# Transposed self-attention q and k from stationary weight chunks, and y's products ahead of hot's transpositions

## The chip, the cores and the metric

One core of one Trainium2 chip runs the whole kernel. The metric is the device time of one execution in microseconds (us), as the median of several runs; lower is better.

## The reference

One Perceiver layer over 32 batch rows of 64 latents, width 128, all in float32. Cut to what matters:

```python
x = x + xattn(layernorm(x), ctx)      # 16 heads of 64, 1601 context rows, clip to +-11, softmax
x = x + attn(layernorm(x))            # self-attention over the 64 latents
x = x + ffn(layernorm(x))             # 8 experts of 32 hidden, one picked per row

def attn(h):                          # 16 query heads, 4 key and value heads, 64 wide
    q, k, v = h @ Wq, h @ Wk, h @ Wv
    q, k = rope(q), rope(k)           # even' = even*cos - odd*sin, odd' = even*sin + odd*cos
    s = where(causal, q @ k.T / 8, -1e30)
    return softmax(s) @ v @ Wo        # each key head serves 4 query heads
```

## The kernel before

The work goes over 16 pairs of batch rows (128 latent rows, the partition count). Iteration p is written as 26 slots (`STEPS`), 13 context tiles for each of the two batch rows. In each slot TensorE makes the scores of one tile (`scores`) and, three slots behind (`LAG`), the weighed sum of an earlier one (`weigh_lagging`). Both are three passes over high and low halves, two products 512 wide each, and all of them are recorded on L1379. In a slot ScalarE takes the exp (L900) and the high half `p_hi` (L777), and VectorE clips (L1249) and makes the low half `p_lo` (L982). TensorE's weigh waits for `p_lo`; the scores of a slot wait for an exp two slots back.

Around this run, written out by hand slot by slot in `back`, `front` and the preparation of the next pair, three other stages: while pair p is at its cross-attention, pair p-1 is in its front half (cross-attention output y, layernorm, self-attention projections and similarities), pair p-2 in its back half (self-attention values, output product, experts), and the context of pair p+1 is normalised, transposed (L1455) and split. Iteration 0 has no front, iteration 1 no back, and the last (p = 15) prepares nothing. A tail after the loop finishes the last two pairs. Each engine executes its own list strictly in order and waits on semaphores. All side products go through two PSUM banks, `bank_a` and `bank_b`, whose users take turns in an order given by the tables `A_FRONT`, `B_FRONT` and so on (`use_a`, `use_b`).

What the change touches:

- Slot 10: `back` gives the products hot (three bf16 transpositions of the picked expert's mask into `bank_b`, L1665 and L1667), which wait for `hot_ready` and for the bank's earlier use, drained by VectorE's q_lo (L1033). Then `front` gives y (16 products into `bank_a`, L1580), which waits for GpSimd's division of the cross-attention output and for the Gelu of slot 9 (L840, L841) to have drained the bank. VectorE uses hot's result first and then y's, in slot 11.
- Slots 13 and 14: q in two products 512 wide (L1588, L1590) and k in one of 256 (L1593), with the transposed hidden state `h_t` stationary. The rows of latents stand on the partitions. ScalarE copies them to `qk`.
- Slots 15 to 17: the rotation of 20 heads, on even and odd elements at stride 2. GpSimd makes even*sin and odd*cos (L676, L677) and their sum (L682), VectorE the other two products and the difference (L1188, L1190, L1193).
- Slots 18 and 19: ten transpositions of the rotated rows (L1606, L1611) through both banks; ScalarE copies them into `q_t` (L875, L878) and, block-diagonally, `k_diag` (L884).
- Slot 20: eight products of q and keys (L1620), all 128 rows high, half of `k_diag` being zero. In slots 21 to 25 VectorE and ScalarE make the softmax, in slots 0 and 1 of the next iteration TensorE transposes it (L1631).
- Tail: the same for the last pair, with its own banks (L1717 transpositions, L1728 similarities).

A float32 product shows as two weight loads and two matmuls in the profile, a transposition as one of each.

Of the kernel before, what the change touches and what calls it, by code (L numbers as in the profile page):

```python
# [23 lines left out]
HEADS, HEAD_DIM = 16, 64  # L24
INNER = HEADS * HEAD_DIM
KV_HEADS = 4
# [22 lines left out]
CONSTS = [("ident", 128), ("cos", HEAD_DIM // 2), ("sin", HEAD_DIM // 2), ("mask", TOKENS), ("rank", EXPERTS)]  # L49
# [13 lines left out]
A_FRONT = [(10, "y"), (12, "h1t"), (13, "q0"), (14, "k"), (15, "v"), (18, "tr0"), (19, "tr2"), (20, "s0")]  # L63
B_FRONT = [(13, "q1"), (18, "tr1"), (20, "s1")]
# [67 lines left out]
def perceiver_kernel(nc, x, ctx_in, consts, kept, project, values, small, bo, b2, out):  # L132
# [10 lines left out]
    with stack:  # L143
# [191 lines left out]
        rope = [shared[:, i * QK * HALF_D:(i + 1) * QK * HALF_D].rearrange("p (h d) -> p h d", h=QK) for i in range(4)]  # L335
# [6 lines left out]

        q_t = share("av_t").rearrange("p (b c n) -> p b c n", b=2, c=CHUNKS)
# [52 lines left out]
        rope_odd_ready = sem("rope_odd_ready")  # L396
        max_ready = sem("max_ready")
# [87 lines left out]
        last_tr = sem("last_tr")  # L485
        last_q_t, last_k_diag = sem("last_q_t"), sem("last_k_diag")
# [10 lines left out]
        h1t_bank, q0_bank, k_bank, q1_bank, v_bank, q0t_bank = y_banks  # L497
        kt_bank, q1t_bank = h1t_bank, q0_bank
        s_banks = [k_bank, q1_bank]
        pt_banks = [[bank_a[:, :], bank_b[:, :]], [v_bank, s_banks[1]]]  # L500
        pv14_banks = [bank_a[:, :], bank_b[:, :]]
        pv15_banks = [[kt_bank, q0t_bank], [q1t_bank, s_banks[0]]]
        wo15_bank, xht15_bank, ul15_bank, hot15_bank, w215_bank = v_bank, q0t_bank, kt_bank, s_banks[1], bank_a[:, :]
# [4 lines left out]
        q_t15 = expo[2][:, :].rearrange("p (b c n) -> p b c n", b=2, c=CHUNKS)  # L508
# [3 lines left out]
        rotated = M[:, :, :].rearrange("p h n -> p (h n)")[:, 0:QK * HEAD_DIM].rearrange("p (h d) -> p h d", h=QK)  # L512
        rotated_row = rotated.rearrange("p h d -> p (h d)")
        rope_q0 = ctx[0][:, 0:8, :].rearrange("p t n -> p (t n)").rearrange("p (k h d) -> p k h d", k=4, h=8)
        rope_k = ctx[0][:, 8:12, :].rearrange("p t n -> p (t n)").rearrange("p (k h d) -> p k h d", k=4, h=KV_HEADS)
        rope_q1 = ctx[1][:, 0:8, :].rearrange("p t n -> p (t n)").rearrange("p (k h d) -> p k h d", k=4, h=8)

        def even_odd(row):
            pairs_of = row.rearrange("p h (d two) -> p h d two", two=2)
            return pairs_of[:, :, :, 0], pairs_of[:, :, :, 1]  # L520

        def angles(heads):
            return [const(name).unsqueeze(1).broadcast_to([128, heads, HALF_D]) for name in ("cos", "sin")]
# [40 lines left out]
        with nc.Block() as block:  # L564
# [78 lines left out]
            def _(pool):  # L643
# [69 lines left out]
                def tail():  # L713
# [13 lines left out]
                    for h0, heads, scratch, ready, step in ((HEADS, KV_HEADS, rope_k, last_k_row, 0), (8, 8, rope_q1, last_q1_row, 3)):  # L727
                        pool.wait_ge(ready, 1)
                        even, odd = even_odd(qk[:, h0:h0 + heads, :])
                        cos, sin = angles(heads)  # L730
# [3 lines left out]
                        nc.gpsimd.tensor_tensor(even_odd(rotated[:, h0:h0 + heads, :])[1], scratch[:, 2], scratch[:, 3],  # L734
                                                ALU.add).then_inc(last_rope_pool, 1)
# [11 lines left out]
            def _(act):  # L747
# [8 lines left out]
                def high_t(it, name, B, b, r):  # L756
                    ps, filled, _, count = bank(it, name)
                    act.wait_ge(filled, count)
                    if since(B, 1):
# [3 lines left out]
                                   ps[:, 0:n * 128].rearrange("p (t n) -> p t n", t=n)).then_inc(xt_hi_ready, 1)  # L763

# [37 lines left out]
                def side(it, i):  # L802
# [50 lines left out]
                    if it.front and i == 14:  # L853
                        act.wait_ge(a_filled, it.a("q0"))
                        nc.scalar.copy(qk_row[:, 0:512], bank_a[:, :]).then_inc(a_drained, 1)
                        act.wait_ge(b_filled, it.b("q1"))
                        nc.scalar.copy(qk_row[:, 512:1024], bank_b[:, :]).then_inc(b_drained, 1)
                    if it.front and i == 15:
                        act.wait_ge(a_filled, it.a("k"))
                        nc.scalar.copy(qk_row[:, INNER:], bank_a[:, 0:KV_HEADS * HEAD_DIM]).then_inc(a_drained, 1)  # L860
# [11 lines left out]
                    if it.front and i == 19:  # L872
                        by_row = q_t[:, :, :, :].rearrange("p b c n -> p c b n")
                        act.wait_ge(a_filled, it.a("tr0"))
                        nc.scalar.copy(by_row[:, 0:4, :, :],  # L875
                                       bank_a[:, :].rearrange("p (c b n) -> p c b n", c=4, b=2)).then_inc(a_drained, 1)
                        act.wait_ge(b_filled, it.b("tr1"))
                        nc.scalar.copy(by_row[:, 4:8, :, :],  # L878
                                       bank_b[:, :].rearrange("p (c b n) -> p c b n", c=4, b=2)).then_inc(b_drained, 1)
# [30 lines left out]
                def tail():  # L910
# [19 lines left out]
                    nc.scalar.copy(qk_row[:, INNER:], k_bank[:, 0:KV_HEADS * HEAD_DIM]).then_inc(last_k_row, 1)  # L930
                    act.wait_ge(last_q1, 1)
                    nc.scalar.copy(qk_row[:, 512:1024], q1_bank).then_inc(last_q1_row, 1)
# [6 lines left out]
                    by_row = q_t15.rearrange("p b c n -> p c b n")  # L939
                    act.wait_ge(last_tr, 1)  # L940
                    nc.scalar.copy(by_row[:, 0:4, :, :], q0t_bank.rearrange("p (c b n) -> p c b n", c=4, b=2)).then_inc(last_q_t, 1)
                    act.wait_ge(last_tr, 2)
                    for half in range(2):
                        on = slice(64 * half, 64 * half + 64)
                        last = nc.scalar.copy(k_diag[on, :, :, on],
                                              kt_bank[on, 0:256].rearrange("p (k b n) -> p b k n", k=2, b=2))
                    last.then_inc(last_k_diag, 1)
                    act.wait_ge(last_tr, 3)
# [919 lines left out]
```

## Time and profile before

| | |
|---|---|
| time, median of 3 runs (lowest to highest) | 1589.78 us (1589.63 to 1591.85) |
| time of the profiled execution | 1592.08 us |
| its span, first to last instruction | 1590.3 us |
| mean granted clock of TensorE | 0.995 |
| TensorE, VectorE, ScalarE, GpSimd busy | 98%, 86%, 72%, 46% |
| chain that ended last, by engine | TensorE 62%, VectorE 24%, ScalarE 8%, issue 5% |

Times are us from the start of the span. PE is TensorE, PEld its weight loads (they overlap the products), DVE VectorE, ACT ScalarE, POOL GpSimd. A row names the engine, the line, the operation, output <- inputs, and how many instructions are merged in it; what stands in square brackets is the idle time ahead of the instruction and what ended it. "Issue" is time in which the profile shows nothing that was waited for. Products are pipelined, so a busy TensorE is not TensorE at its peak.

### The profile page before, as it was taken

Reading aid. Unit: us, or ns where it says so; the run is one execution under the profiler, and the core shown is the slowest. Engines: PE = TensorE matmul, PEld = TensorE weight load, DVE = VectorE, ACT = ScalarE, POOL = GpSimd, SP = SyncE. Lnnn points to the kernel's source line nnn. Section 1 sums busy time; section 2 is a strip of 40 time slices with the busy share of each in tenths; the row PEclk is TensorE's granted clock in tenths of the full one; section 3 lists DMA queues with packets and bytes.
Section 4 is the critical chain, followed back from the end, with each engine's and each line's share of the span. In section 5 each row is a group of like instructions: output and inputs, shape, how many; then the busy total and the mean of one; then the engine's idle time right before and its main releaser. Section 6 shows DMA issues by size and latency. Waiting matters only on the chain.

```text
span 1590.3 us, 22932 instructions
## 1 busy us (share of the span) xinstructions
PE 1553.9 (98%) x7926; PEld 1264.5 (80%) x7926; DVE 1366.2 (86%) x2617; ACT 1145.4 (72%) x1482; POOL 730.9 (46%) x708
## 2 busy tenths in 40 slices
PE   7999999999999999999999999999999999999996
PEld 6877788887878878787887878878888788878875
DVE  6888998979889798997979989798897989988784
ACT  5676777777777776777767777777777767777762
POOL 4554633555534554444546434555344545434212
PEclk9999999999999999999999999999999999999997
DMA  3111110011110011110111110111110111000000
GB/s 127 59 38 35 38 35 20 21 36 39 35 40 29 8 39 37 38 35 2 38 37 38 35 39 2 37 38 35 40 35 3 38 37 39 35 11 8 17 1 4
DMA packets 21109, 50.72 MB, mean 32 GB/s; under 512 B 4185, under 2 KB 12674, under 8 KB 20610
## 3 DMA queue, kind: packets, MB, share of 16 engines
q1 hardware_dynamic: 20994, 49.25, 9.4%
q8 instruction: 64, 1.05, 0.3%
q14 instruction: 51, 0.42, 0.1%
HBM read 47.95 MB, written 1.17 MB: 31 GB/s over the span
## 4 chain that ended last, share of the span: by engine, by line
PE 62%; DVE 24%; ACT 8%; issue 5%; DMA 0%; POOL 0%; ACTq 0%; POOLq 0%; DVEq 0%
PE out_ps L1379 22%; PE score_ps L1379 22%; DVE p_lo L982 9%; DVE expo L1249 4%; PE bank_a L1580 4%; ACT p_hi L777 2%; PE bank_b L1455 2%; PE bank_a L1649 2%; DVE xh_lo L1007 2%; DVE xt_lo L1001 1%; PE bank_b L1567 1%; DVE q_lo L1033 1%; ACT L900 1%; ACT L840 1%; DVE att L1210 1%
## 5 line engine op out<-in xcount | busy, mean ns | idle before, releaser
L900 ACT ACTIVATE expo<-score_ps 128x1024 f32<-128x1024 f32 (+1 forms) x416 | 427.8, 1028 | 269.0 <-PE score_ps L1379 266.9
L982 DVE TENSOR_TENSOR p_lo<-expo,p_hi 128x1024 fp32r<-128x1024 f32 (+1 forms) x416 | 543.8, 1307 | 12.5 <-ACT p_hi L777 12.1
L777 ACT CAST p_hi<-expo 128x1024 fp32r<-128x1024 f32 (+1 forms) x416 | 434.2, 1044 | 42.1 <-PE out_ps L1379 20.3
L1249 DVE TENSOR_SCALAR expo<-expo 128x1024 f32<-128x1024 f32 (+1 forms) x416 | 332.7, 800 | 92.1 <-ACT expo L900 91.9
L290 POOL TENSOR_SCALAR ctx<-ctx,neg_mean,rstd 128x127 f32<-128x127 f32 (+1 forms) x416 | 344.1, 840 | 3.7
L1379 PE MATMUL score_ps<-q_hi,xt_hi 128*128 128x512 f32 x830 | 292.9, 434 | 0.0
L1379 PE MATMUL out_ps<-p_hi,xh_hi 128*128 128x512 f32 (+1 forms) x832 | 264.9, 399 | 7.0 <-DVE p_lo L982 4.9
L1379 PE MATMUL score_ps<-q_lo,xt_hi 128*128 128x512 f32 x830 | 259.0, 393 | 0.0
L1379 PE MATMUL out_ps<-p_lo,xh_hi 128*128 128x512 f32 (+1 forms) x832 | 258.2, 391 | 0.0
L1379 PE MATMUL score_ps<-q_hi,xt_lo 128*128 128x512 f32 x830 | 257.8, 392 | 0.0
L1379 PE MATMUL out_ps<-p_hi,xh_lo 128*128 128x512 f32 (+1 forms) x832 | 257.5, 391 | 0.0
L659 POOL TENSOR_TENSOR o_t<-o_t,shared 128x512 f32<-128x512 f32 x60 | 105.2, 1772 | 201.2 <-DMA shared<-recip_row 201.2
L1379 PEld LDWEIGHTS out_ps<-p_hi,xh_hi 128*128 128x128 f32 (+1 forms) x832 | 150.7, 188 | 51.6 <-DVE p_lo L982 19.3
L1379 PEld LDWEIGHTS out_ps<-p_lo,xh_hi 128*128 128x128 f32 (+1 forms) x832 | 156.2, 188 | 35.2
L1379 PEld LDWEIGHTS score_ps<-q_hi,xt_lo 128*128 128x128 f32 x830 | 152.5, 184 | 39.3
L1379 PEld LDWEIGHTS out_ps<-p_hi,xh_lo 128*128 128x128 f32 (+1 forms) x832 | 156.2, 188 | 34.6
L1379 PEld LDWEIGHTS score_ps<-q_lo,xt_hi 128*128 128x128 f32 x830 | 152.6, 184 | 39.1
L1379 PEld LDWEIGHTS score_ps<-q_hi,xt_hi 128*128 128x128 f32 x830 | 132.7, 187 | 19.7 <-issue 7.2
L647 POOL TENSOR_TENSOR t_rstd<-t_ve,neg_half 128x1 f32<-128x1 f32 x32 | 22.6, 706 | 208.8 <-DVE t_ve L1018 208.8
L299 POOL TENSOR_TENSOR rstd<-var_eps,neg_half 128x13 f32<-128x13 f32 (+1 forms) x32 | 90.5, 2827 | 38.2 <-DVE var_eps L268 38.1
L676 POOL TENSOR_TENSOR shared<-qk,consts_sb 128x640 f32<-128x640 f32 x15 | 24.6, 1638 | 160.0 <-ACT qk L860 160.0
L255 DVE BATCH_NORM_STATS2 stats<-ctx 128x6 f32<-128x128 f32 (+1 forms) x416 | 92.8, 274 | 1.4 <-DMA ctx<-in_ctx 1.4
(333 smaller groups left out, 1889.2 us busy)
## 6 DMA issues: line engine op xcount, KB each, us to landing
ctx<-in_ctx SPq DMA_DIRECT2D x32, 768.0 KB
shared<-recip_row SPq DMA_DIRECT2D x30, 512.0 KB, 3.6
kept_sb<-in_kept SPq DMA_DIRECT2D x1, 1412.0 KB, 5.8
shared<-in_project SPq DMA_DIRECT2D x1, 1090.0 KB, 5.1
ctx<-in_ctx SPq DMA_DIRECT2D x32, 32.5 KB
xq<-in_x SPq DMA_DIRECT2D x16, 64.0 KB, 4.3
kept_sb<-in_values SPq DMA_DIRECT2D x1, 1024.0 KB, 9.1
res<-in_x SPq DMA_DIRECT2D x16, 64.0 KB, 3.8
```

The costliest lines, as they stand in the source:

```text
L255: last = nc.vector.bn_stats(stats[0:m, t, :], ctx[b][0:m, t, :])
L290: last = nc.gpsimd.tensor_scalar(ctx[b][0:m, t, 1:DIM], ctx[b][0:m, t, 1:DIM], neg_mean[0:m, t:t + 1], rstd[0:m, t:t + 1], ALU.add, ALU.mult)
L299: nc.gpsimd.tensor_tensor(rstd[:, at:TILES], var_eps[:, at:TILES], neg_half[:, at:TILES], ALU.pow).then_inc(rstd_ready, 1)
L659: nc.gpsimd.tensor_tensor(o, o, factors[:, h:h + HEADS // 2, :], ALU.mult).then_inc(o_ready, 1)
L777: nc.scalar.copy(p_hi[i % P_BUFFERS][0:m, :], e_buffer(parity, i)[0:m, :]).then_inc(p_hi_ready, 1)
L900: nc.scalar.activation(e_buffer(it.parity, i)[0:m, :], score_ps[i % 2][0:m, :], ACT.Exp).then_inc(exp_ready, 1)
L982: nc.vector.tensor_tensor(p_lo[k][0:m, :], e_buffer(parity, i)[0:m, :], p_hi[k][0:m, :].bitcast(f32), ALU.subtract).then_inc(p_lo_ready, 1)
L1007: nc.vector.tensor_tensor(xh_lo[b][:, :, :], ctx[b][:, :, :], xh_hi[b][:, :, :].bitcast(f32), ALU.subtract).then_inc(xh_lo_ready, 1)
L1249: nc.vector.tensor_scalar(e, e, float(np.exp(-CLIP)), float(np.exp(CLIP)), ALU.max, ALU.min).then_inc(clipped, 1)
L1379: last = nc.tensor.matmul(ps[:, 512 * bank:512 * bank + 512], lhs, rhs[bank], start=begins, stop=ends)
L1455: last = nc.tensor.transpose(ps[:, k * 128:(k + 1) * 128], ctx[b][:, t, :], ident)
L1580: last = nc.tensor.matmul(bank_a[:, 0:DIM], o_t[:, h, :], N[:, h, 0:DIM], start=(h == 0), stop=(h == HEADS - 1))
```

## The change

The self-attention's q and k are made transposed at once: each chunk of 128 weight columns is the stationary operand and `h_t` the moving one. The weight columns are reordered on the host so that a chunk holds, for all four key groups, the even or the odd elements of one query head (32 per group). Heads' elements then stand on the partitions and latents in the free dimension, the rotation works on two contiguous halves, and the ten transpositions and the copies into `q_t` go. Keys are spread into `k_diag` by four ScalarE copies (32 partitions each) in slot 19, behind the rotations. A similarity is now the sum of an even and an odd product, and each product is 64 rows high: 16 products, the two halves of the partitions in turn, into `bank_a` and `bank_b`. The tables of cos and sin are 64 columns wide rather than 32. In slot 10 the order of y and hot on TensorE is turned round. The tail is changed in the same way, with other banks.

```diff
-A_FRONT = [(10, "y"), (12, "h1t"), (13, "q0"), (14, "k"), (15, "v"), (18, "tr0"), (19, "tr2"), (20, "s0")]
-B_FRONT = [(13, "q1"), (18, "tr1"), (20, "s1")]
+A_FRONT = [(10, "y"), (12, "h1t"), (13, "q0"), (14, "k"), (15, "v"), (20, "s0")]
+B_FRONT = [(13, "q1"), (20, "s1")]
...
         def rotations():
-            pairs_of = qk[:, :, :].rearrange("p h (d two) -> p h d two", two=2)
-            cos = const("cos").unsqueeze(1).broadcast_to([128, QK, HALF_D])
-            sin = const("sin").unsqueeze(1).broadcast_to([128, QK, HALF_D])
-            return pairs_of[:, :, :, 0], pairs_of[:, :, :, 1], cos, sin
+            both = [flat_qk[:, 640 * two:640 * two + 640].rearrange("p (c n) -> p c n", n=TOKENS) for two in range(2)]
+            return (*both, *(const(name).unsqueeze(1).broadcast_to([128, 10, TOKENS]) for name in ("cos", "sin")))
...
+                def spread_keys(rows_of):
+                    for k in range(KV_HEADS):
+                        on, at = slice(32 * k, 32 * k + 32), TOKENS * (k % 2)
+                        last = nc.scalar.copy(k_diag[on, :, :, at:at + TOKENS],
+                                              rows_of[on, :, :, 4, :])
+                    return last
...
                     if it.front and i == 19:
-                        by_row = q_t[:, :, :, :].rearrange("p b c n -> p c b n")
-                        act.wait_ge(a_filled, it.a("tr0"))
-                        nc.scalar.copy(by_row[:, 0:4, :, :],
-                                       bank_a[:, :].rearrange("p (c b n) -> p c b n", c=4, b=2)).then_inc(a_drained, 1)
...
-                    if it.front and i == 20:
-                        act.wait_ge(a_filled, it.a("tr2"))
-                        for half in range(2):
-                            on = slice(64 * half, 64 * half + 64)
-                            last = nc.scalar.copy(k_diag[on, :, :, on],
-                                                  bank_a[on, 0:256].rearrange("p (k b n) -> p b k n", k=2, b=2))
-                        last.then_inc(a_drained, 1)
+                        act.wait_ge(rope_even_ready, r + 1)
+                        act.wait_ge(rope_odd_ready, r + 1)
+                        spread_keys(qk_by_parity).then_inc(k_diag_ready, 1)
...
+                        if it.front and i == 10:
+                            front(it, i, r)
                         if it.back:
                             back(it, i, s)
-                        if it.front:
+                        if it.front and i != 10:
                             front(it, i, r)
...
+                def transposed(ps, w, which):
+                    for n, c in enumerate(which):
+                        last = nc.tensor.matmul(ps[:, n * 128:(n + 1) * 128], w[:, c * 128:(c + 1) * 128], h_t[0][:, :], start=True, stop=True)
+                    return last
+
+                def similarities(q, banks, begins, filled):
+                    for c in range(2):
+                        for b in range(2):
+                            for two in range(2):
+                                for part in range(2):
+                                    on = slice(64 * part, 64 * part + 64)
+                                    ends = two == 1 if begins else (two == 1 and c == 1 and b == 1)
+                                    last = nc.tensor.matmul(banks[part][:, (2 * c + b) * 128:(2 * c + b + 1) * 128],
+                                                            q[on, two, b, 2 * c:2 * c + 2, :].rearrange("p c n -> p (c n)"),
+                                                            k_diag[on, two, b, :], start=begins and two == 0, stop=ends)
+                                    if c == 1 and b == 1 and two == 1:
+                                        last.then_inc(filled[part], 1)
...
                     if i == 13:
                         use_a(it, "q0")
-                        nc.tensor.matmul(bank_a[:, :], h_t[0][:, :], wq[:, 0:512], start=True, stop=True).then_inc(a_filled, 1)
+                        transposed(bank_a, wq, range(0, 4)).then_inc(a_filled, 1)
                         use_b(it, "q1")
-                        nc.tensor.matmul(bank_b[:, :], h_t[0][:, :], wq[:, 512:1024], start=True, stop=True).then_inc(b_filled, 1)
+                        transposed(bank_b, wq, range(4, 8)).then_inc(b_filled, 1)
...
-                    if i == 18:
-                        pe.wait_ge(rope_even_ready, r + 1)
-                        pe.wait_ge(rope_odd_ready, r + 1)
...
                     if i == 20:
                         use_b(it, "s1")
                         use_a(it, "s0")
...
+                        pe.wait_ge(k_diag_ready, r + 1)
+                        similarities(qk_by_parity, (bank_a, bank_b), True, (a_filled, b_filled))
...
+                    for part in range(2):
+                        masked(part)
                     pe.wait_ge(last_k_diag, 1)
-                    similarities(0)
                     pe.wait_ge(last_rope_dve, 12)
                     pe.wait_ge(last_rope_pool, 6)
...
+                    similarities(rotated, s_banks, False, (last_s, last_s))
```

## Rows read from the trace of the kernel before

**Rows 1.** The page, parts 1 and 4: busy time, the chain's shares.
```profile
PE 1553.9 (98%) x7926; PEld 1264.5 (80%) x7926; DVE 1366.2 (86%) x2617; ACT 1145.4 (72%) x1482; POOL 730.9 (46%) x708
PE 62%; DVE 24%; ACT 8%; issue 5%; DMA 0%; POOL 0%; ACTq 0%; POOLq 0%; DVEq 0%
```

**Rows 2.** The chain in order of time, 526 to 625: start, duration, piece.
```profile
546.95 1.40 PE out_ps L1379 x6
...
550.57 0.59 ACT xt_hi L762
...
551.19 0.69 DVE xt_lo L1001
...
588.22 0.66 PE bank_b L1631 x4
...
622.02 0.28 PE bank_b L1665 x2
```

**Rows 3.** Windows: stretch, length, busy PE, PEld, DVE, ACT, POOL; clock, DMA.
```profile
647.00:684.50 37.50, 37.08 (x185) 29.55 (x183) 36.86 (x63) 28.70 (x35) 20.80 (x18) 1.00 0.12 40
...
1510.00:1535.00 25.00, 25.00 (x125) 21.02 (x124) 21.61 (x23) 18.15 (x23) 2.94 (x2) 1.00 0.00 1
```

**Rows 4.** VectorE's waits, 647.5 to 684.6: total, times, longest.
```profile
DVE xt_lo L1001 <- ACT xt_hi L762: 0.2, 1, 0.2
DVE q_lo L1033 <- ACT q_hi L846: 0.2, 1, 0.2
```

**Rows 5.** The chain in order of time, 1488 to 1590, last iteration.
```profile
1501.22 0.86 PE bank_a L1588 x2
...
1505.70 0.43 PE bank_a L1593 x2
...
1517.97 0.44 PE bank_a L1606 x4
...
1521.60 0.22 PE bank_a L1611 x2
...
1524.59 0.89 PE bank_a L1620 x8
```

**Rows 6.** Timeline of TensorE, products 64 rows high: start, duration, instruction.
```profile
12.97 0.34 PE L1486 MATMUL out_ps<-o_t 64*128 64x128 f32 x1 [0.77 <-DVE o_t L1081]
...
14.75 0.27 PE L1486 MATMUL score_ps<-o_t 64*128 64x128 f32 x1
...
38.30 0.61 PE L1379 MATMUL out_ps<-p_hi,xh_lo 128*128 128x512 f32 x2
...
41.39 0.62 PE L1379 MATMUL score_ps<-q_lo,xt_hi 128*128 128x512 f32 x2
```

**Rows 7.** Timeline of TensorE's weight loads, slot 10 of two iterations.
```profile
622.01 0.11 PEld L1665 LDWEIGHTS bank_b<-ident,hot 128*128 128x128 bf16 x2 [0.61 <-DVE q_lo L1033]
...
1487.58 0.12 PEld L1665 LDWEIGHTS bank_b<-ident,hot 128*128 128x128 bf16 x2 [0.26 <-issue]
```

**Rows 8.** Timeline of ScalarE, GpSimd and VectorE, slots 9, 19 and 17.
```profile
617.12 0.36 ACT L841 ACTIVATE shared<-bank_a,b1c 128x128 f32<-128x128 f32 x1
...
659.59 0.74 ACT L884 COPY k_diag<-bank_a 64x256 f32<-64x256 f32 x2
...
650.23 1.89 POOL L682 TENSOR_TENSOR qk<-shared 128x640 f32<-128x640 f32 x1 [4.11 <-DVE shared L1188]
...
651.20 2.00 DVE L982 TENSOR_TENSOR p_lo<-expo,p_hi 128x1024 fp32r<-128x1024 f32 x1
```

**Rows 9.** Groups of GpSimd instructions: busy, mean ns, idle before.
```profile
L723 POOL TENSOR_TENSOR expo<-expo 128x128 f32<-128x128 f32 x5 | 2.3, 454 | 2.9 <-ACT expo L916 2.5
...
L732 POOL TENSOR_TENSOR ctx<-qk,consts_sb 128x128 f32<-128x128 f32 x1 | 0.5, 458 | 0.0
```

**Rows 10.** Timeline of VectorE in the tail.
```profile
1560.44 0.99 DVE L1287 TENSOR_TENSOR M<-ctx 128x256 f32<-128x256 f32 x1
...
1565.42 0.69 DVE L1336 TENSOR_REDUCE att_max<-score_ps 128x8 f32<-128x512 f32 x1 [0.85 <-PE score_ps L1728]
1566.14 0.69 DVE L1338 TENSOR_TENSOR att<-score_ps,att_max 128x512 f32<-128x512 f32 x1
```

More of the change, by code:

```diff
@@ L46 @@
 SUMMED = DIM + 1
-CONSTS = [("ident", 128), ("cos", HEAD_DIM // 2), ("sin", HEAD_DIM // 2), ("mask", TOKENS), ("rank", EXPERTS)]
+CONSTS = [("ident", 128), ("cos", TOKENS), ("sin", TOKENS), ("mask", TOKENS), ("rank", EXPERTS)]
 KEPT = [("wq_attn", INNER), ("wk_attn", KV_HEADS * HEAD_DIM), ("wv_attn", KV_HEADS * HEAD_DIM), ("wo2", CHUNKS * DIM), ("w2", 2 * DIM), ("wg", EXPERTS)]
@@ L511, in perceiver_kernel, with by_parity, from_bank, angles @@
         y_recip = expo[3][:, 7 * DIM:7 * DIM + HEADS]
[L512 to L523, printed above, removed]
+        def by_parity(row):
+            return row.rearrange("p (two b c n) -> p two b c n", two=2, b=2, n=TOKENS)
+        def from_bank(ps):
+            return ps.rearrange("p (two c b n) -> p two b c n", two=2, b=2, n=TOKENS)
+        qk_by_parity = by_parity(flat_qk)
+        rotated = by_parity(M[:, :, :].rearrange("p h n -> p (h n)")[:, 0:QK * HEAD_DIM])
+        rope_q0 = ctx[0][:, 0:8, :].rearrange("p t n -> p (t n)").rearrange("p (k b c n) -> p k b c n", k=4, b=2, n=TOKENS)
+        rope_k = ctx[0][:, 8:12, :].rearrange("p t n -> p (t n)").rearrange("p (k b c n) -> p k b c n", k=4, b=2, n=TOKENS)
+        rope_q1 = ctx[1][:, 0:8, :].rearrange("p t n -> p (t n)").rearrange("p (k b c n) -> p k b c n", k=4, b=2, n=TOKENS)
+        def angles(chunks):
+            return [const(name).unsqueeze(1).unsqueeze(1).broadcast_to([128, 2, chunks, TOKENS]) for name in ("cos", "sin")]
         def e_buffer(parity, i):
@@ L938, in tail @@
                     last.then_inc(last_v_diag, 1)
[L939 to L948, printed above, removed]
-                    nc.scalar.copy(by_row[:, 4:8, :, :], q1t_bank.rearrange("p (c b n) -> p c b n", c=4, b=2)).then_inc(last_q_t, 1)
+                    act.wait_ge(last_rope_dve, 9)
+                    act.wait_ge(last_rope_pool, 3)
+                    spread_keys(rotated).then_inc(last_k_diag, 1)
                     for part in range(2):
@@ L1279, in add_wo, with rope_even @@
                     row_stats(1, res[s % 2], 4 * LAST + 2 * k, 1.0 + EPS, EPS * EPS)
-                def rope_even(ps, h0, heads, scratch, step):
-                    even, odd = even_odd(ps.rearrange("p (h d) -> p h d", h=heads))
-                    cos, sin = angles(heads)
+                def rope_even(ps, of, scratch, step):
+                    n = of.stop - of.start
+                    even, odd = from_bank(ps)[:, 0], from_bank(ps)[:, 1]
+                    cos, sin = angles(n)
                     nc.vector.tensor_tensor(scratch[:, 0], even, cos, ALU.mult).then_inc(last_rope_dve, 1)
@@ L1723, in masked @@
                                          start=True, stop=False)
-                    def similarities(part):
-                        for c in range(2):
-                            for b in range(2):
-                                last = nc.tensor.matmul(s_banks[part][:, (2 * c + b) * 128:(2 * c + b + 1) * 128],
-                                                        q_t15[:, b, 4 * part + 2 * c:4 * part + 2 * c + 2, :].rearrange("p c n -> p (c n)"),
-                                                        k_diag[:, b, part, :], start=False, stop=(c == 1 and b == 1))
-                        last.then_inc(last_s, 1)
                     end = Iteration(PAIRS, 0)
```

103 lines of the change are left out of this document (33 added, 70 removed).

## The prediction

> **What bounds the kernel now.** I read the page first: busy shares and shares of the chain [rows 1]. TensorE is busy 98% of the span and is 62% of the chain, VectorE 86% and 24%. Read alone, that says that work taken from TensorE comes back in full. The chain in order of time, over one of the iterations that repeat, says something narrower [rows 2]: TensorE is the path up to slot 15 (the piece at 546.95), ScalarE hands over to VectorE (550.57), and TensorE is the path again from 588.22, where in slot 1 of the next iteration it had waited for VectorE's scaled probabilities. At 622.02 it starts slot 10 late.
>
> What VectorE does between those two hand-overs is in the windows [rows 3] and its waits [rows 4]: 36.86 us busy of 37.50, and 0.2 us twice for ScalarE, the first at the hand-over itself. VectorE executes in order, so between slots 16 and 0 it is a full belt: TensorE may run ahead of it but cannot shorten it. The changed slots 18 to 20 lie under this belt; slots 10, 13 and 14 lie where TensorE sets the time. In the last iteration (p = 15), which prepares no next pair, the belt is thinner and TensorE is busy 25.00 of 25.00 us [rows 3], so there the changed slots do count.
>
> **The change part by part.** *Removed on TensorE:* in slot 18 two groups of four transpositions at 0.44 us, in slot 19 two at 0.22 [rows 5]: 1.10 us per iteration, for the 15 iterations with a front half.
>
> *Projections, slots 13 and 14.* q0 and q1 cost 0.86 us each as one product 512 wide, k 0.43 [rows 5]. As four chunks each they are 8 instructions (a float32 product is two passes). The dearest like row is L1620, x8 in 0.89, so 0.111 us an instruction: 16 of them are 1.78 against 1.72, and k's four 0.44 against 0.43. That is +0.07 us on TensorE, in a stretch where it counts.
>
> *Similarities, slot 20.* Before: 16 instructions, 2 x 0.89 = 1.78 us [rows 5]. After: 32 instructions of 64 rows, halves of the array in turn. The start-up products L1486 do just that: 16 pairs start between 12.97 and 14.75, 0.112 us a pair, so 1.80 us [rows 6]. Entering and leaving 64-row work has a price too: 16 such instructions of one half (L1517) lie between the pair of 38.30 and that of 41.39, which is 3.09 less two pairs of 0.46 (six products of rows 2 take about 1.40), so 2.17 against 1.78 for 16 of full height. I add that 0.39: 2.19 us, +0.41. The bounds are 1.78 (pairs overlap, no price of entry) and 32 x 0.111 + 0.39 = 3.94 (no overlap); I take the row of the same form.
>
> The Trainium skill (TensorE: Matmul & The Clock Gate, LDWEIGHTS) speaks against this part: a weight load takes its columns over 1.2 GHz whatever its rows, 107 ns for 128, so that 32 loads in line would be 3.4 us, an estimate from that page; the paired rows at 12.97 to 14.75 do not agree, and what it would do to the time is the second rival below.
>
> So TensorE's slots 18 to 20 get 1.10 - 0.41 = 0.69 us lighter. In iterations 1 to 14 I count nothing for it: the belt hides it. If that cover were absent it would be worth 14 x 0.69 = 9.7 us.
>
> *y ahead of hot, slot 10.* hot's first weight load stood 0.61 us behind VectorE's q_lo (which frees the bank), where in the last iteration, with no such bank use ahead, the same load stood 0.26 us for nothing but issue [rows 7]. The difference, 0.35 us, is a stall at the head of the queue with y's 32 instructions behind it. y needs bank_a drained by the Gelu of slot 9, which starts at 617.12 and takes 0.36 [rows 8], over 4 us ahead of slot 10; so y starts at once and the bank is free long before hot comes. The gain is 0.35 in iterations 2 to 14; iteration 1 has no hot and the last no stall. What becomes late is hot, by y's 32 x 0.111 = 3.6 us. VectorE waits for it in slot 11 ahead of y's residual, so the expert mask is made behind the wait rather than before it. That is a copy and a product of small tiles, while VectorE's next exp waits for scores that TensorE issues after both. I cost this at nothing; the cover is VectorE's wait for y, which it has today too.
>
> *ScalarE.* Two 512-wide copies of rotated q go; keys are spread by four copies rather than two. Two take 0.74 us [rows 8], four about 1.5. They stand in slot 19 ahead of that slot's exp and wait there for the rotations instead of TensorE waiting in slot 18. ScalarE is not the belt; nothing is counted.
>
> *Rotations.* Same element counts on VectorE and GpSimd, halves now in contiguous runs. GpSimd's 128 x 128 ops took 458 ns with stride 2 (L732) and 454 without (L723) [rows 9]: stride has no price there, so no change; below that, a gain of some tenths, is not excluded.
>
> *Constants.* cos and sin double, 64 more columns, in a load at the start that the chain does not show: nothing.
>
> *Tail.* Transpositions and q copies go, so the similarities need only VectorE's last rotation (from 1560.44, 0.99 us, ends 1561.43) [rows 10]. 1.80 us of pairs and some 0.15 to the signal bring both banks at about 1563.4. Max and subtraction take VectorE 1.41 us a bank (1565.42 to 1566.14 plus 0.69), so it is through at 1566.2 rather than 1566.83: 0.6 us. Longer idleness of TensorE there may move its clock; I allow 1.5 us either way.
>
> **Sum.** 13 x (0.35 - 0.07) = 3.6; iteration 1: -0.1; last iteration: 0.69 - 0.07, less about 0.1 of waiting for VectorE's weights, 0.5; tail 0.6. Together 4.6 us. The profiled execution took 1592.1 us, which gives 1587.5; it lies 2.3 above the median of the runs, 1589.8, so the median to expect is 1585.2.
>
> **Rivals.**
> *TensorE's relief arrives in full.* For it: the 98% and the 62%. Against it: a belt with no gap. Then each of iterations 2 to 14 gives 0.35 - 0.07 + 0.69 = 0.97, so 12.6; iteration 1 gives 0.6, the end 1.1: 14.3 us, 1575.5.
>
> *The halves do not overlap*, so that part of the change doesn't do what it says. Similarities take 3.94 us, 2.16 more than before. Under the belt TensorE is then 1.06 us heavier per iteration, about what it has spare there (it also waited in slot 18); iterations up to 14 keep their 3.5. The last pays 1.10 - 0.07 - 2.16 = -1.1, and the tail turns from +0.6 to -1.2. Left over is 1.2 us: 1588.6, no change. For it: the skill's rule; against it: the paired row, in another place and without accumulation over two products.
>
> *The belt gets longer: slower.* Place: VectorE's p_lo at 651.20, which takes 2.00 us because GpSimd's addition of the odd half (650.23, 1.89 us) holds it [rows 8]; that is the only collision of the rotations on the belt. The Trainium skill states such a lock for two-input VectorE operations against GpSimd (SBUF — State Buffer, SBUF: two separate sides); the trace agrees, since p_lo ends 1.1 us after 652.12. If the new layout made this addition longer by x, the belt grows by x fourteen times. It eats the gain at x = 0.33 and makes the kernel slower by 0.2% at x = 0.56. At 2.55 us, x = 0.66, it costs 9.2: 1594.4. Against it: stride 2 becomes stride 1.
>
> **How the numbers follow.** Chances: forecast 0.58, full relief 0.16, no overlap 0.16, longer belt 0.10. 0.2% is 3.2 us, about what a measurement here can tell from none. The forecast's own range is 1582 to 1588 (stall gain 0.2 to 0.5 each, tail 1.5 either way), so about 0.14 of its 0.58 falls within 0.2%. Faster: 0.44 + 0.16 = 0.60. Same: 0.14 and 0.14 of the no-overlap case, 0.28. Slower: the belt and the rest, 0.12. The range 1574.5 to 1591 takes in the full relief and the no-overlap case and leaves out the longer belt and anything beyond the full relief.
>
> **What would show it.** Right: slot 10 starts with y with no wait ahead; the belt again some 36.9 us busy of 37.5; TensorE with new waits for p_lo and for the scaled probabilities between slots 18 and 1, adding up to about what was taken away; 32 similarity instructions at about 0.056 us each; the iterations shorter by about 0.3 us and no more. Wrong: VectorE's belt shorter, or gaps in it, with iterations shorter by 1 us; similarities near 4 us; hot's late arrival seen as idle VectorE in slot 11 with the next scores late.

## The result, and the profile after

The changed kernel takes 1586.3 us (median of 20 runs, 1585.2 to 1588.2), the kernel before 1590.2 (20 runs, 1588.9 to 1591.9): ratio 0.9975, interval 0.9969 to 0.9982, so 3.9 us or 0.25% faster. The profiled execution took 1585.5 us. In the lines below the weighing products are L1369, y L1592, hot L1658 and L1660, the transposed projections L1568, the similarities L1579, p_lo L971 and the spread of k L767.

The page first, parts 1 and 4:
```profile
PE 1541.9 (97%) x8246; PEld 1266.4 (80%) x8246; DVE 1365.8 (86%) x2617; ACT 1144.7 (72%) x1483; POOL 743.9 (47%) x708
PE 66%; DVE 26%; issue 3%; ACT 3%; DMA 0%; POOL 0%; ACTq 0%; POOLq 0%; DVEq 0%
```
Against [rows 1], TensorE lost 12.0 us of busy time, three times what the median lost. The two windows that answer to [rows 3] show where that lies:
```profile
549.75:587.25 37.50, 36.50 (x191) 28.47 (x190) 36.80 (x64) 28.55 (x36) 20.89 (x18) 1.00 0.12 40
1507.00:1532.00 25.00, 25.00 (x133) 20.32 (x132) 21.77 (x23) 18.54 (x24) 2.54 (x2) 1.00 0.00 1
```
Between slots 16 and 0 VectorE is as full as it was (36.80 of 37.50 us, 36.86 before) and TensorE 0.58 us emptier. What TensorE does with that shows in the waits of its weight loads over one whole iteration, from y to y, first before, then after (total, times, longest):
```profile
PEld out_ps L1379 <- DVE p_lo L982: 1.2, 3, 0.7
PEld bank_b L1665 <- DVE q_lo L1033: 0.6, 1, 0.6
...
PEld bank_b L1631 <- DVE att L1048: 0.5, 1, 0.5
PEld bank_b L1606 <- DVE xt_lo L1001: 0.4, 1, 0.4
PEld bank_a L1606 <- DVE qk L1193: 0.4, 1, 0.4
```
```profile
PEld out_ps L1369 <- DVE p_lo L971: 2.8, 5, 0.9
PEld bank_b L1624 <- DVE att L1037: 0.5, 1, 0.5
PEld bank_a L1579 <- issue: 0.4, 1, 0.4
```
The 0.6 us ahead of hot is gone, and so are the two waits of the transpositions (L1606); the wait for p_lo has grown by 1.6 us.

The timelines of TensorE and VectorE around slot 10 (start, duration, instruction, wait):
```profile
524.07 0.62 PE L1369 MATMUL out_ps<-p_hi,xh_lo 128*128 128x512 f32 x2
524.52 3.73 PE L1592 MATMUL bank_a<-N,o_t 128*128 128x128 f32 x32
528.09 0.28 PE L1658 MATMUL bank_b<-ident,hot 128*128 128x128 bf16 x2
...
528.57 0.28 DVE L1158 COPY hot_t<-bank_b 8x128 f32<-8x128 f32 x1 [0.69 <-PE bank_b L1660]
...
529.10 0.27 DVE L1169 TENSOR_TENSOR res<-bank_a,res 128x128 f32<-128x128 f32 x1
...
531.21 0.82 DVE L1238 TENSOR_SCALAR expo<-expo 128x1024 f32<-128x1024 f32 x1 [0.98 <-ACT expo L895]
```
y follows the weighing without a gap, and hot follows y. VectorE waits 0.69 us for hot, then finds y ready, and still waits 0.98 us for slot 11's exp: hot's lateness costs nothing.

The similarities, and the engines that feed them:
```profile
563.14 0.61 PE L1369 MATMUL out_ps<-p_hi,xh_lo 128*128 128x512 f32 x2
563.68 0.37 PE L1579 MATMUL bank_a<-k_diag,qk 64*128 64x128 f32 x1
563.69 0.37 PE L1579 MATMUL bank_b<-k_diag,qk 64*128 64x128 f32 x1
...
565.46 0.27 PE L1579 MATMUL bank_a<-k_diag,qk 64*128 64x128 f32 x1
565.47 0.27 PE L1579 MATMUL bank_b<-k_diag,qk 64*128 64x128 f32 x1
565.67 0.50 PE L1369 MATMUL score_ps<-q_hi,xt_hi 128*128 128x512 f32 x1
...
552.80 1.89 POOL L680 TENSOR_TENSOR qk<-shared 128x640 f32<-128x640 f32 x1 [4.17 <-DVE shared L1177]
...
553.78 2.00 DVE L971 TENSOR_TENSOR p_lo<-expo,p_hi 128x1024 fp32r<-128x1024 f32 x1
...
558.97 1.64 ACT L767 COPY k_diag<-qk 32x256 f32<-32x256 f32 x4
```
Sixteen pairs start 0.11 us apart. GpSimd's addition and the p_lo that it holds take what they took in [rows 8].

**A table by slot.** One row per step, from the start of a slot's last weighing product (out_ps<-p_hi,xh_lo) to that of the next slot; medians over nine iterations of each profile, in us. A wait in row 18-19 is thus one of slot 19's weighing. Of the 26 steps, those left out move by no more than 0.02 in any column, except 15-16 and 17-18, which e5, e6 and e11 move by 0.12 at most, the one up and the other down. The columns after the second are the experiments, by their numbers.
```
slot   before after   e1    e2    e3    e4    e5    e6    e7    e8   e11
 0- 1   3.92  3.91  3.92  3.91  3.67  3.92  3.65  3.65  3.66  3.91  3.65
10-11   7.16  6.80  6.79  7.16  7.15  6.79  7.16  6.79  6.80  6.79  6.79
13-14   4.48  4.54  4.48  4.54  4.48  4.54  4.48  4.54  4.54  4.54  4.54
14-15   3.63  3.66  3.63  3.67  3.63  3.66  3.63  3.66  3.66  3.66  3.66
18-19   4.16  3.53  4.15  3.52  4.17  3.53  4.17  3.53  3.53  3.52  2.72
19-20   2.98  2.75  2.98  2.73  2.98  2.72  2.99  2.73  2.73  2.73  3.59
20-21   4.52  4.93  4.52  4.93  4.52  4.93  4.52  4.93  6.39  4.04  4.97
21-22   2.72  3.06  2.72  3.10  2.72  2.72  2.72  2.72  2.72  3.98  2.72
23-24   4.20  4.33  4.21  4.33  3.65  3.85  3.64  3.65  3.64  4.31  3.65
all 26 96.30 96.08 95.96 96.42 95.52 95.22 95.49 94.72 96.20 96.05 94.81
```
The first two columns are the result: -0.36 in slot 10, +0.09 at the projections, -0.86 at the removed transpositions, +0.41 at the similarities, and then +0.34 and +0.13 of waits for p_lo (in the weighing of slots 22 and 24). From slot 18 to 24 the sum is +0.02: the whole relief is given back by the time slot 24 weighs.

### The profile page after: what moved, and what is told of

It is laid out like the page before. It is cut to its first block, busy times and chain, and to the rows that moved or that the text cites. A ratio compares the mean times of both kernels' runs of the same rounds, so it can differ in the third digit from the quotient of the medians.

```text
span 1583.7 us, 23572 instructions
## 1 busy us (share of the span) xinstructions
PE 1541.9 (97%) x8246; PEld 1266.4 (80%) x8246; DVE 1365.8 (86%) x2617; ACT 1144.7 (72%) x1483; POOL 743.9 (47%) x708
## 4 chain that ended last, share of the span: by engine, by line
PE 66%; DVE 26%; issue 3%; ACT 3%; DMA 0%; POOL 0%; ACTq 0%; POOLq 0%; DVEq 0%
PE out_ps L1369 25%; PE score_ps L1369 24%; DVE p_lo L971 10%; DVE expo L1238 4%; PE bank_a L1592 3%; DVE xh_lo L996 2%; PE bank_b L1445 2%; PE bank_b L1559 2%; PE bank_a L1642 2%; DVE xt_lo L990 1%; PE bank_a L1568 1%; DVE att L1199 1%; DVE att L1191 1%; DVE att_max L1197 1%; DVE mean_var L263 1%
## 5 line engine op out<-in xcount | busy, mean ns | idle before, releaser
L971 DVE TENSOR_TENSOR p_lo<-expo,p_hi 128x1024 fp32r<-128x1024 f32 (+1 forms) x416 | 540.9, 1300 | 12.7 <-ACT p_hi L783 12.3
L290 POOL TENSOR_SCALAR ctx<-ctx,neg_mean,rstd 128x127 f32<-128x127 f32 (+1 forms) x416 | 357.3, 873 | 3.7
L1369 PE MATMUL score_ps<-q_hi,xt_hi 128*128 128x512 f32 x830 | 285.8, 425 | 0.0
L1369 PE MATMUL out_ps<-p_hi,xh_hi 128*128 128x512 f32 (+1 forms) x832 | 268.0, 403 | 17.0 <-DVE p_lo L971 14.1
L1369 PE MATMUL score_ps<-q_lo,xt_hi 128*128 128x512 f32 x830 | 259.1, 393 | 0.0
L1369 PE MATMUL out_ps<-p_lo,xh_hi 128*128 128x512 f32 (+1 forms) x832 | 258.2, 391 | 0.0
L1369 PE MATMUL out_ps<-p_hi,xh_lo 128*128 128x512 f32 (+1 forms) x832 | 257.6, 391 | 0.0
L1369 PE MATMUL score_ps<-q_hi,xt_lo 128*128 128x512 f32 x830 | 257.6, 391 | 0.0
L1369 PEld LDWEIGHTS out_ps<-p_hi,xh_hi 128*128 128x128 f32 (+1 forms) x832 | 148.3, 188 | 71.9 <-DVE p_lo L971 41.8
L657 POOL TENSOR_TENSOR o_t<-o_t,shared 128x512 f32<-128x512 f32 x60 | 105.5, 1779 | 202.9 <-DMA shared<-recip_row 202.9
L1369 PEld LDWEIGHTS out_ps<-p_lo,xh_hi 128*128 128x128 f32 (+1 forms) x832 | 156.2, 188 | 35.0
L1369 PEld LDWEIGHTS score_ps<-q_hi,xt_lo 128*128 128x128 f32 x830 | 152.5, 184 | 39.4
L1369 PEld LDWEIGHTS out_ps<-p_hi,xh_lo 128*128 128x128 f32 (+1 forms) x832 | 156.2, 188 | 34.6
L1369 PEld LDWEIGHTS score_ps<-q_lo,xt_hi 128*128 128x128 f32 x830 | 152.6, 184 | 38.9
L1369 PEld LDWEIGHTS score_ps<-q_hi,xt_hi 128*128 128x128 f32 x830 | 133.6, 187 | 17.7
L674 POOL TENSOR_TENSOR shared<-qk,consts_sb 128x640 f32<-128x640 f32 x15 | 24.3, 1619 | 143.8 <-ACT qk L866 143.8
```

The lines of the kernel that those rows point to most:

```text
L290: last = nc.gpsimd.tensor_scalar(ctx[b][0:m, t, 1:DIM], ctx[b][0:m, t, 1:DIM], neg_mean[0:m, t:t + 1], rstd[0:m, t:t + 1], ALU.add, ALU.mult)
L657: nc.gpsimd.tensor_tensor(o, o, factors[:, h:h + HEADS // 2, :], ALU.mult).then_inc(o_ready, 1)
L971: nc.vector.tensor_tensor(p_lo[k][0:m, :], e_buffer(parity, i)[0:m, :], p_hi[k][0:m, :].bitcast(f32), ALU.subtract).then_inc(p_lo_ready, 1)
L1369: last = nc.tensor.matmul(ps[:, 512 * bank:512 * bank + 512], lhs, rhs[bank], start=begins, stop=ends)
```

## Experiments

Ratios are to the kernel before, run in turn on the same chip.

| kernel | median us | ratio | interval |
|---|---|---|---|
| e1 swap alone | 1585.4 | 0.9965 | 0.9953 to 0.9977 |
| e2 transposed q and k alone | 1591.5 | 1.0008 | 0.9999 to 1.0016 |
| e3 row sums moved, on before | 1580.0 | 0.9933 | 0.9921 to 0.9945 |
| e4 the same, on the changed kernel | 1573.4 | 0.9895 | 0.9882 to 0.9908 |
| e5 row sums and aggregation moved, on before | 1578.4 | 0.9928 | 0.9916 to 0.9941 |
| e6 the same, on the changed kernel | 1567.3 | 0.9859 | 0.9845 to 0.9872 |
| e7 halves one after the other | 1589.7 | 0.9999 | 0.9990 to 1.0008 |
| e8 half of the similarities | 1584.6 | 0.9969 | 0.9958 to 0.9981 |
| e11 e6 with the rotation later | 1568.0 | 0.9852 | 0.9835 to 0.9868 |

**The two parts, each alone.** e1 is the kernel before with
```diff
+if it.front and i == 10:
+    front(it, i, r)
 if it.back:
     back(it, i, s)
-if it.front:
+if it.front and i != 10:
     front(it, i, r)
```
and e2 is the changed kernel without these lines.

> Kernel before with one edit: in slot 10 y's products are issued in front of hot's. My theory (the stall of 0.35 us behind the wait for hot is all that the swap takes away, in 13 iterations, and nothing in slots 16 to 0 gives it back): 4.5 us faster than before, ratio 0.9972; the path from slot 7 to slot 8 of the next weighing 0.35 us shorter; the chain through VectorE from slot 16 to slot 0 still 37.0 us. Rival (the swap only shifts hot, whose lateness VectorE gives back in slots 10 to 12): within 0.2%.

> Changed kernel with y's products put back behind hot's in slot 10; everything of the transposed q and k stays. My theory (TensorE's relief of 0.69 us per iteration lies under VectorE's row of work from slot 16 to slot 0, the projections cost 0.08 us more in each of 13 iterations, the last iteration and the tail give back about 1 us): within 1 us of before, ratio 0.9994 to 1.0006. Rival (the relief counts in every iteration): 8 to 9 us faster, ratio 0.9945.

The swap alone gives 5.6 us by its ratio, and 4.6 over the iterations (from slot 10's last weighing product in iteration 1 to that in the last, 1345.7 before and 1341.1 in e1), where 4.5 was forecast; the rest of the 5.6 lies outside them, where the clock also plays a part (below). The transposed q and k alone cost 1.3 (the interval reaches from -0.2 to 2.5). Together that is 4.3, which agrees with the 3.9 of the whole. In e2 the wait of hot is back:
```profile
PEld bank_b L1656 <- DVE q_lo L1022: 0.6, 1, 0.6
```
Both rivals fall. The first theory holds in e1. In e2 it holds in kind, as the relief does not count, but the iterations lose 2.1 us where 1.0 was reckoned, and the ratio of 1.0008 is just outside the 0.9994 to 1.0006 that it named. All of the gain in the iterations is the swap's; the other part is 0.12 us per iteration on the wrong side, 0.09 of it the projections.

**Lightening VectorE, on both kernels.** In e3 and e4
```diff
-STATS1 = {12: (0, 2), 13: (2, 5), 14: (5, 8), 18: (8, 10), 19: (10, 13)}
+STATS1 = {12: (0, 3), 13: (3, 6), 14: (6, 9), 15: (9, 13)}
```
and in e5 and e6
```diff
-STATS1 = {12: (0, 2), 13: (2, 5), 14: (5, 8), 18: (8, 10), 19: (10, 13)}
+STATS1 = {11: (0, 3), 12: (3, 6), 13: (6, 9), 14: (9, 13)}
-AGGR0, AGGR1 = 8, 20
+AGGR0, AGGR1 = 8, 15
```

> Kernel before, VectorE's five row sums of slots 18 and 19 moved into slots 12 to 15, where VectorE is idle for a third of the time: VectorE's row of work between slots 16 and 0 loses 5 x 0.27 = 1.37 us. If VectorE's row alone set that stretch, 1.37 x 14 = 19 us faster. My theory: TensorE is busy for 37.08 of the 37.50 us of that stretch, so it takes over as the bound after at most 0.42 us: 2 to 6 us faster (ratio 0.996 to 0.999). If TensorE alone sets the stretch: same time.

> The same move of five row sums in the changed kernel. My theory: here TensorE is busy for 36.50 of the 37.50 us, so 0.7 to 1.0 us per iteration of the relief comes out once VectorE's row is shorter: 9 to 14 us faster than the changed kernel, 13 to 18 us faster than before (ratio 0.989 to 0.992), and clearly more than the same move gives on the kernel before. Rival (TensorE's relief lies elsewhere or was eaten by the 64-row products): the gain is the same as the move has on the kernel before.

e3 contradicts what I expected of it. The kernel before was 10.7 us faster, 0.78 us per iteration, although its TensorE had only 0.42 us without work in 37.50. "Busy" there was not "needed": the Trainium skill (Perfetto Trace Analysis, Identifying the Most-Contended Engine) says that the busy share of matmuls is not a good measure of how close a kernel is to its limit, because they are pipelined, and this trace agrees. The move took 0.93 us from VectorE, not 1.37: the five row sums overlap each other, and stand 0.34 and 0.59 us from what follows them. VectorE's chain from the start of xt_lo in slot 16 to the start of the last scaled probabilities in slot 0 went from 36.29 to 35.43 us in e3 and from 36.31 to 35.50 in e4 (medians of nine iterations). e4 gained hardly more than e3 (0.86 against 0.78 per iteration), so at this point the rival was the better one: VectorE still set the time in e4. That e4's ratio lies in the range of its theory is no proof of it: VectorE's relief was worth more on both kernels than I had allowed. The waits over one iteration, e3 and then e4, say what comes next:
```profile
PEld bank_b L1665 <- DVE q_lo L1033: 0.6, 1, 0.6
...
PEld out_ps L1379 <- DVE p_lo L982: 0.3, 1, 0.3
PEld bank_b L1631 <- DVE att L1048: 0.2, 1, 0.2
```
```profile
PEld out_ps L1369 <- DVE p_lo L971: 1.9, 4, 0.9
PEld bank_b L1624 <- DVE att L1037: 0.5, 1, 0.5
```
Of the waits that follow slot 20, hardly any is left in e3; e4 still has room.

> Kernel before, with the five row sums and also the aggregation of the 13 tiles (0.95 us with its two scalar steps behind it 1.24 us) moved out of slots 16 to 0, into slots 11 to 15. With the row sums alone moved, the chain through VectorE in that stretch became 0.79 us shorter and TensorE shows no wait there any more. Theory A (TensorE is now the bound of that stretch in the kernel before): no more than 0.2 us per iteration beyond the move of the row sums, ratio to before 0.991 to 0.9935. Theory B (VectorE's chain alone still sets it): another 1.2 us in each of 14 iterations, ratio 0.982 to 0.984.

> The same move in the changed kernel, where TensorE with the row sums alone moved still waited 0.5 us for VectorE in that stretch. Theory A (TensorE's relief of 0.45 us in slots 18 to 20 becomes time only when VectorE's chain is shorter than TensorE's): about 0.5 us in each of 14 iterations beyond the move of the row sums, ratio to before 0.984 to 0.987, so that this pair of kernels differs by 6 us more than the swap alone explains. Theory B: another 1.2 us per iteration, as in the kernel before, and the pair differs by no more than the swap and the projections (4 us).

Theory A, on both. The kernel before gains nothing more (0.9928 after 0.9933); the changed one gains another 0.5 us per iteration (0.9859 after 0.9895). VectorE's chain is now shorter than TensorE's in both, and VectorE itself waits for the next exp, which it never did in these slots; e5 and e6:
```profile
DVE expo L1249 <- ACT expo L900: 1.0, 1, 1.0
```
```profile
DVE expo L1238 <- ACT expo L895: 0.5, 1, 0.5
```
The pair differs by 11.1 us: by the table 0.37 in slot 10, less 0.09 at the projections, and 0.49 in slots 18 to 21 (-0.64, -0.26, +0.41), together 0.77 per iteration. Over the iterations that is 10.2 us (1334.0 and 1323.8, measured as for e1), and the last iteration gives 0.4 more. So the relief of the transposed q and k is real and hidden, worth 14 x 0.49 = 6.9 us once VectorE is out of its way, of which the projections take back 14 x 0.09 = 1.3. e6 is 1.2% faster than the changed kernel and the fastest version here, together with e11.

**The load on TensorE, up and down.** e7 puts part in the outermost loop of the similarities; e8 leaves out the products of the first of each two dimensions in the 15 iterations, half of the sum.
```diff
-for c in range(2):
-    for b in range(2):
-        for two in range(2):
-            for part in range(2):
+for part in range(2):
+    for c in range(2):
+        for b in range(2):
+            for two in range(2):
```

> Changed kernel, similarities with part as the outermost loop: all 16 products of one half of the rows, then all 16 of the other, instead of alternating. If it is the alternation that lets two 64-row products share their time, slot 20 takes 0.39 + 32 x 0.11 = 3.9 us instead of 2.19; TensorE has about 0.9 us of waits for VectorE to spend there, so 0.8 us per iteration come through: 10 to 13 us slower than the changed kernel, ratio to before 1.003 to 1.006. Rival (the products are paired by the hardware in whatever order, or one product alone takes less): same time as the changed kernel, ratio 0.9975.

> Changed kernel that leaves out half of the similarities' products in the 15 iterations (the products of the first of each two dimensions are not made, so 8 pairs instead of 16). TensorE's slot 20 loses 8 x 0.11 = 0.9 us. Theory (VectorE's chain sets slots 16 to 0): the wait for p_lo grows by as much, time of the changed kernel within 1 us, ratio to before 0.9970 to 0.9980. Rival (TensorE is the bound there): 12 us faster than the changed kernel, ratio 0.990.

e8 is the cleanest test of the cover: 0.89 us less in the step from slot 20, 0.92 us more in the step from slot 21, and no time gained in the iterations. Its waits over an iteration:
```profile
PEld out_ps L1369 <- DVE p_lo L971: 3.6, 5, 1.4
```
e7 comes between its two theories. The alternation does matter: slot 20 takes 1.46 us more. Its timeline shows why it is not 1.76:
```profile
564.87 1.71 PE L1579 MATMUL bank_a<-k_diag,qk 64*128 64x128 f32 x13
566.31 0.37 PE L1579 MATMUL bank_b<-k_diag,qk 64*128 64x128 f32 x1
566.42 0.27 PE L1579 MATMUL bank_a<-k_diag,qk 64*128 64x128 f32 x1
...
566.75 1.61 PE L1579 MATMUL bank_b<-k_diag,qk 64*128 64x128 f32 x13
...
564.87 1.63 PEld L1579 LDWEIGHTS bank_a<-k_diag,qk 64*128 64x128 f32 x14 [0.35 <-issue]
```
Thirteen products of one half go at 0.11 us each, the last three side by side with the first three of the other half, then thirteen more. A product of 64 rows alone costs as much as a pair. The Trainium skill (TensorE: Matmul & The Clock Gate, What overlaps and what doesn't) has weight loads overlap products in flight only where the rows differ. The trace does not bear out that limit: loads and products of the same half run side by side from 564.87 on. Why one half alone goes at 0.11 us a product is not shown. Of the 1.46 us, 1.28 were taken from waits (21-22: -0.34, 23-24: -0.69, 0-1: -0.25), and 0.12 per iteration came through by the sums. The time is 3.8 us above the changed kernel by the two ratios, not 10 to 13; 0.12 x 14 and 1.46 each for the last iteration and the tail, where nothing covers it, would be 4.6. I had taken TensorE's spare time from the waits that its products show, 0.9 us, and it was 1.3.

**What is left at slot 18.** e11 is e6 with
```diff
-if it.front and 16 <= i <= 17:
+if it.front and i in (16, 18):
```
so that VectorE's last two rotation steps follow the p_lo that it makes in its slot 18; TensorE waits for that one in slot 19.

> The changed kernel with row sums and aggregation moved to slots 11 to 15, and VectorE's last two rotation steps (0.81 and 0.83 us) issued in slot 18 instead of 17, behind the p_lo that slot 18's weighing needs. There TensorE still waited 0.5 us (0.9 at the weight load) in slot 18, and the relief that arrived was 0.49 us of the 0.69 reckoned. Theory (the missing 0.2 us is that wait): the step from slot 18 to slot 19 falls from 3.53 to about 3.3 us, 3 to 7 us faster than without this move, ratio to before 0.981 to 0.984. Rival (the spread of k on ScalarE and the exp behind it become late instead): same as without it, 0.986.

The theory falls. The wait that the expectation places in slot 18 is the one in step 18-19, at the weighing of slot 19. It moves by one slot, from e6 (first row, slot 19) to e11 (second, slot 20), and the table has 18-19 at -0.81 and 19-20 at +0.86:
```profile
554.95 0.73 PE L1369 MATMUL out_ps<-p_hi,xh_hi 128*128 128x512 f32 x2 [0.52 <-DVE p_lo L971]
```
```profile
558.03 0.74 PE L1369 MATMUL out_ps<-p_hi,xh_hi 128*128 128x512 f32 x2 [0.58 <-DVE p_lo L971]
```
VectorE has 1.64 us of rotation to fit in ahead of the similarities, and in both places tried some p_lo is late by it. The rival's number fits, its mechanism does not: in e11 the late p_lo stands behind the rotation on VectorE with no wait between them, and the similarities do not wait for the spread of k. Part of what the move could give goes to ScalarE: ahead of the rotation VectorE now waits 0.56 us for xt_hi, which it did not in e6.

**The end of the kernel, twice more.** Both kernels once more, unchanged.

> The kernel before once more, unchanged, for a second profile. From the first y products to the last, 1349.6 us as in the first profile, within 1 us. The stretch from the last y products to the end was 98.8 us in the first profile, with the granted clock at 0.5 in part of it. Theory (where the half clock falls in that stretch differs from execution to execution of one kernel): it comes out anywhere from 95.5 to 99 us. Rival (it is fixed by the kernel): 98.8 again, within 0.3.

> The changed kernel once more, unchanged. From the first y products to the last, 1346.0 us within 1 us; the stretch behind it was 96.0 us. Theory (the half clock wanders): 94.5 to 98 us. Rival: 96.0 again, within 0.3.

They took 1590.8 and 1587.3 us, one execution each. The groups of y's products with the first and last start, before (first profile and second), then after (first and second); their spans were 1590.3, 1589.0, 1583.7 and 1585.5:
```profile
L1580 PE MATMUL bank_a<-N,o_t x480: 270/275/377, 141.9 to 1491.5; 128*128 128x128 f32 x160
```
```profile
L1580 PE MATMUL bank_a<-N,o_t x480: 270/275/377, 143.7 to 1493.3; 128*128 128x128 f32 x160
```
```profile
L1592 PE MATMUL bank_a<-N,o_t x480: 270/275/275, 141.7 to 1487.7; 128*128 128x128 f32 x160
```
```profile
L1592 PE MATMUL bank_a<-N,o_t x480: 270/275/275, 143.1 to 1489.2; 128*128 128x128 f32 x160
```
From first to last: 1349.6 and 1349.6 before, 1346.0 and 1346.1 after, 3.5 us less each time. But 0.4 of that is not shorter iterations. In the last iteration y stands behind hot before the change and ahead of it after it (first profiles, before and then after):
```profile
1487.13 0.61 PE L1379 MATMUL out_ps<-p_hi,xh_lo 128*128 128x512 f32 x2
...
1487.96 3.84 PE L1580 MATMUL bank_a<-N,o_t 128*128 128x128 f32 x32
```
```profile
1483.75 0.62 PE L1369 MATMUL out_ps<-p_hi,xh_lo 128*128 128x512 f32 x2
1484.20 3.73 PE L1592 MATMUL bank_a<-N,o_t 128*128 128x128 f32 x32
```
y starts 0.83 us behind that weighing product before and 0.45 after. From slot 10's last weighing product in iteration 1 to that in the last, the two profiles of before have 1345.7 us each, those of after 1342.5 and 1342.7: the iterations give 3.2 and 2.9 us. From the last y to the end: 98.8 and 95.7 before, 96.0 and 96.3 after. What moves there is the clock; one window in the first and in the second profile of before (the granted clock stands behind POOL's share):
```profile
1576.00:1580.00 4.00, 4.00 (x18) 3.50 (x17) 0.29 (x1) 0.00 (x0) 0.00 (x0) 0.50 0.07 20
```
```profile
1576.00:1580.00 4.00, 2.49 (x19) 2.15 (x18) 1.38 (x7) 0.06 (x1) 0.24 (x1) 1.00 0.08 20
```
In the first execution these 4 us lie in a stretch at half clock (1.2 GHz, the lower of the two levels), which began between 1568 and 1572, after TensorE had been busy for 2.17 of the 4 us ahead of 1568; in the second they are back at the higher level, 2.4 GHz. The first such stretch behind the loop lasts 10.2 us in the first profile of before, a third of that in the second and two thirds in both of after. For before the wandering is shown, 3.1 us from one execution to the next; the two of after differ by only 0.3, which the rival would have allowed for that kernel.

## Why the prediction came out

**The iterations.** Forecast 0.35 - 0.07 in 13 of them less 0.1 in the first, 3.5 us; measured 3.2 and 2.9 between the weighings of slot 10. The stall was taken as the difference of the same load's wait in two places [rows 7], 0.61 - 0.26; slot 10 became 0.36 shorter, and e1 shows that the swap does it alone. The projections cost 0.09 where 0.07 was reckoned, and slots 18 to 24 another 0.02.

**The similarities.** Reckoned 2.19 us from the start-up pairs and a price of entry [rows 6]. A step without side work takes 2.72 in the table, slot 20 takes 4.93, so 2.21; it grew by 0.41, the number forecast. The Trainium skill (TensorEngine Tiling, Key Properties) says that TensorE drains when the tiling mode changes; a price of entry fits that: 2.21 us for 16 pairs that start 0.11 apart and would fill 1.8.

**The cover.** Forecast: 0.69 us of relief per iteration, worth nothing under VectorE's belt [rows 3, 4]. That step holds: +0.02 over slots 18 to 24, the belt at 36.80 of 37.50 us, nothing gained by e8. Rival one, full relief, is out with e2 and e8. The waits came back as p_lo's, in the weighing of slots 19, 22 and 24, as forecast. The wait for the scaled probabilities, which the prediction also expected to grow, did not (0.5 us before and after). **What the relief would be worth without the cover was mis-sized:** 9.7 us by the sum of the instructions, 6.9 by e5 and e6. The 1.10 us of transpositions shortened their two slots only by 0.86 to 0.90: TensorE had waited there for xt_lo and qk, and now waits longer for p_lo. In e11 this wait moved and didn't go.

**hot late by y.** 3.57 us (524.52 to 528.09), 3.6 forecast; slots 11 to 13 are unchanged in e1. Nothing, as reckoned.

**Last iteration and tail.** Forecast 0.5 and 0.6. The changed slots of the last iteration gave 0.4. In the tail both banks' shifted scores came 0.5 us earlier against the start of the stretch (from 1566.83 to 1562.54, less 3.79 that was ahead of it already). The step named VectorE's last rotation as what the similarities wait for. It was a tie:
```profile
1556.00 1.65 ACT L767 COPY k_diag<-M 32x256 f32<-32x256 f32 x4 [0.57 <-DVE M L1277]
...
1556.67 0.97 DVE L1277 TENSOR_TENSOR M<-ctx 128x256 f32<-128x256 f32 x1
...
1557.74 0.34 PE L1579 MATMUL score_ps<-k_diag,M 64*128 64x128 f32 x1 [0.88 <-ACT k_diag L767]
...
1560.52 0.69 DVE L1328 TENSOR_TENSOR att<-score_ps,att_max 128x512 f32<-128x512 f32 x1
1561.85 0.69 DVE L1328 TENSOR_TENSOR att<-out_ps,att_max 128x512 f32<-128x512 f32 x1
```
The spread of k on ScalarE, reckoned at 1.5 us and nothing, took 1.65 and ended at 1557.65, VectorE's rotation at 1557.64. **The step missed that copy as a gate**; here it cost nothing, since the other gate stood beside it. The tail's gain, 0.5 up to this point, is smaller than what the clock does to the same kernel behind it. So of the 3.9 us measured (2.8 to 4.9 by the interval; 4.6 forecast) 2.9 to 3.2 in the iterations and 0.4 in the last one are shown. What the tail adds lies in a stretch that varies by 3, and how near the total comes to the forecast is in part luck.

**The other rivals.** Halves that don't overlap: priced at 3.94 us for the similarities and a total of 1.2 us faster; e7 took 3.65 and came out 0.2 faster than before, no change either way. The mechanism and its verdict were right, the actual order makes the halves overlap, and the rival is out. A longer belt through GpSimd's addition: its mean over 15 is 1873 ns, 1874 before, so it is out.

**The base.** The forecast took 2.3 us off because the profiled execution of before lay above the median. The second profile shows one reason: the first had the longer half-clock stretch in its tail, and 98.8 us behind the last y where the second had 95.7.

## To carry to other kernels

Ask for each stretch which engine has no gap, and count relief on any other engine as nothing there; a table of steps from slot to slot, of two profiles, then shows at once where a relief is given back. Work that is ready goes ahead of an instruction that waits at the head of an in-order queue, and the size of such a stall is the wait of the same instruction where nothing holds it, taken off. A relief that measures as nothing may still be worth keeping: e5 and e6 differ by 0.7%, where the swap alone accounts for 0.3%.

## What the runs showed of the hardware

The copies that spread the keys are no cheaper for having half the rows: the four of 32 x 256 take 1.64 us (0.41 each), the two of 64 x 256 took 0.74 (0.37 each) [rows 8]. The four read qk and the two read bank_a, so where the small difference comes from is not shown.

VectorE's clip, which reads one tensor and two constants, is held by GpSimd as p_lo is. Below it takes 1.78 us instead of 0.67 and ends 0.55 us after GpSimd's two multiplications. In this profile 47 clips start while such a two-tensor multiplication runs on GpSimd (L657, L674, L675), and 45 of them end 0.55 or 0.56 us behind it, however early they start; the other two stand beside one multiplication that itself took 5.7 us:
```profile
564.96 3.39 POOL L657 TENSOR_TENSOR o_t<-o_t,shared 128x512 f32<-128x512 f32 x2 [10.26 <-DMA shared<-recip_row]
...
567.12 1.78 DVE L1238 TENSOR_SCALAR expo<-expo 128x1024 f32<-128x1024 f32 x1
```
